# The two MLP weight transfers are issued at the first layer norm's turned tiles

## The edit

SyncE waits for the first turned tile of the first layer norm before it issues `aW1`, and for the second before it issues `aW2`. Nothing else differs; order, size and queue of the transfers stay.

```diff
             sp.wait_ge(proj_done, len(PROJ))        # short path; the other branch ends in load_self_attention()
...
+            sp.wait_ge(zt_done, 1)
             sp.dma_start(aW1[:], t["L0_attn_W1"].rearrange("(t p) n -> p t n", p=P)).then_inc(ld_aw1, 16)
-            sp.wait_ge(wout_done, TT)
+            sp.wait_ge(zt_done, TT)
             sp.dma_start(aW2[:], t["L0_attn_W2"].rearrange("(t p) n -> p t n", p=P)).then_inc(ld_aw2, 16)
```

## The program it belongs to

```python
x = x + xattn(ctx_1024, layernorm(x), mask, Wq, Wkv, Wout)

# self-attention layer, x being its layer-normed input
y = layer_norm(x, ln1_w, ln1_b)
x = x + cos_attention(y, W_Q, W_K, W_V, W_O)
y = layer_norm(x, ln2_w, ln2_b)
mlp = gelu(y @ W1 + b1) @ W2 + b2        # W1 256x1024, W2 1024x256, float32
x = x + mlp

x = x + experts(layernorm(x))            # 8 experts, the two best of each token
```

## Baseline

| what | value |
|---|---|
| time, median of 3 runs | 241.93 us (241.66 to 242.39) |
| the profiled execution's own time | 241.59 us |
| its span | 239.8 us |
| TensorE matmul (PE) busy | 232.7 us, 97% |
| TensorE weight load (PEld) busy | 197.4 us, 82% |
| VectorE / ScalarE / GpSimd busy | 130.8 / 114.8 / 58.7 us |
| chain that ended last, by engine | PE 95%, DMA 1%, issue 1%, DVE 1% |
| DMA | 27.51 MB, mean 115 GB/s over the span |

### One profiled run, no edit

The page is one execution under the profiler, slowest core; times in us unless marked ns, Lnnn a source line. Parts: engine busy times, 40 slices in busy tenths (PEclk is TensorE's granted clock), DMA queues, the critical chain, the costliest instruction groups (busy, mean ns, idle before and its releaser), DMA issues.

```text
span 239.8 us, 5239 instructions
## 1 busy us (share of the span) xinstructions
PE 232.7 (97%) x2032; PEld 197.4 (82%) x2032; DVE 130.8 (55%) x348; ACT 114.8 (48%) x262; POOL 58.7 (24%) x94
## 2 busy tenths in 40 slices
PE   7999999999999999999989999999999999999993
PEld 6899876787778777877865397999999999999992
DVE  3798655446543645356135652322547766858573
ACT  1459732332433233332224231765852869878670
POOL 1667445333344242441040001512200000000000
PEclk9999999999999999999999999999999999999999
DMA  5986000000000000009942514280037477988501
GB/s 132 353 289 209 0 1 3 3 0 0 3 3 0 4 0 3 0 0 183 351 111 73 178 28 150 46 300 8 3 107 241 163 260 281 327 287 273 168 0 48
DMA packets 20863, 27.51 MB, mean 115 GB/s; under 512 B 5464, under 2 KB 16480, under 8 KB 20832
## 3 DMA queue, kind: packets, MB, share of 16 engines
q1 hardware_dynamic: 20480, 26.88, 34.8%
q10 hardware_dynamic: 352, 0.22, 0.3%
HBM read 26.84 MB, written 0.26 MB: 113 GB/s over the span
## 4 chain that ended last, share of the span: by engine, by line
PE 95%; DMA 1%; issue 1%; DVE 1%; POOL 0%; DVEq 0%; SPq 0%; ACT 0%
PE bank L738 13%; PE bank L747 12%; PE bank L1121 11%; PE bank L1197 6%; PE bank L797 6%; PE bank L776 5%; PE bank L762 5%; PE bank L964 3%; PE bank L1062 3%; PE bank L1089 3%; PE bank L679 3%; PE bank L698 3%; PE bank L1096 3%; PE bank L1069 3%; PE bank L1203 3%; PE bank L1051 2%
## 5 line engine op out<-in xcount | busy, mean ns | idle before, releaser
L586 POOL TENSOR_SCALAR p_sb<-p_sb,rrec 128x320 f32<-128x320 f32 x30 | 32.2, 1084 | 49.8 <-DVE rrec L1665 49.8
L1332 ACT ACTIVATE p_sb<-s_sb,nmax_s 128x320 f32<-128x320 f32 x32 | 17.7, 555 | 40.1 <-DVE nmax_s L1651 40.1
L1121 PE MATMUL bank<-xg,eW 128*128 128x128 f32 x224 | 26.2, 275 | 0.0
L1121 PEld LDWEIGHTS bank<-xg,eW 128*128 128x128 f32 x224 | 25.6, 192 | 0.3 <-issue 0.3
L1680 DVE COPY v_ctx<-bank 128x512 f32<-128x512 f32 x16 | 11.1, 692 | 21.9 <-PE bank L747 21.9
L1651 DVE CUSTOM_DVE_ANT_0 s_sb<-bank,neg_mask 128x320 f32<-128x320 f32 x32 | 14.4, 488 | 10.4 <-PE bank L762 10.3
L1508 ACT ACTIVATE hT<-bank,vec_cols 128x128 f32<-128x128 f32 x56 | 17.8, 365 | 3.1 <-PE bank L1121 1.6
L1948 DVE TENSOR_TENSOR eW_low<-eW,eW_high 128x2048 fp32r<-128x2048 f32 x7 | 16.0, 2291 | 4.6 <-ACT eW_high L1514 4.6
L738 PE MATMUL bank<-xT_high,Wk_high 128*128 128x256 f32 x80 | 17.7, 302 | 0.0
L1322 ACT ACTIVATE kT<-bank 128x512 f32<-128x512 f32 x16 | 9.6, 602 | 14.8 <-PE bank L738 14.8
L776 PEld LDWEIGHTS bank<-ident,p_sb 128*128 128x128 f32 x96 | 10.3, 140 | 7.5 <-issue 7.4
(11 more groups left out here) (244 smaller groups left out, 485.1 us busy)
## 6 DMA issues: line engine op xcount, KB each, us to landing
eW<-in_L_ffn_W SPq DMA_DIRECT2D x16, 1024.0 KB, 5.7
aW<-in_L_attn_W SPq DMA_DIRECT2D x2, 1024.0 KB, 7.2
Wq<-in_L_xattn_Wq SPq DMA_DIRECT2D x2, 512.0 KB, 6.2
Wk<-in_L_xattn_Wkv SPq DMA_DIRECT2D x2, 512.0 KB, 7.4
keys<-in_ctx SPq DMA_DIRECT2D x4, 256.0 KB, 3.2
Wv<-in_L_xattn_Wkv SPq DMA_DIRECT2D x1, 1024.0 KB, 6.6
Wout<-in_L_xattn_Wout SPq DMA_DIRECT2D x1, 1024.0 KB, 8.6
aWV<-in_L_attn_W_V SPq DMA_DIRECT2D x2, 512.0 KB, 5.9
```

The lines of the kernel that those rows point to most:

```text
L586: pool.tensor_scalar(here, here, rrec[:, j:j + 1], None, ALU.mult).then_inc(p_scaled, 1)
L1121: last = pe.matmul(bank[f % 4][:, 0:tokens], eW1[k][:, d, f * P:(f + 1) * P], tokens_in[:, d, :], start=(d == 0), stop=(d == DT - 1))
L1332: act.activation(p_sb[:, b % 2, j, data_cols(b)], s_sb[:, j, :], ACT.Exp, bias=nmax_s[:, j:j + 1], scale=-1.0, accum_out=rsum[:, n:n + 1]) ...
```

## A guess before measuring

The prediction took TensorE to bound the kernel. The terms on the path summed to 0 us, leaving only second-order effects, so it forecast 241.9 us, with a range of 240.9 to 243.0 us.

## On the chip

The kernel now needs 0.63% less time.

The changed kernel takes 240.15 us (median of 7 runs, 239.97 to 240.93); the kernel before took 241.79 us beside it (7 runs, 241.46 to 242.57). The ratio is 0.9937, 95% interval 0.9911 to 0.9964: 1.6 us faster. The profiled execution took 240.15 us, with a span of 238.4 us against 239.8 us.

A forecast was written before the change was run, and what follows sets the result against it.

The forecast's parts named there:

- TensorE bounds the kernel; no transfer is waited for in this stretch: Chain of waits runs through TensorE for 95% of the span, passing through no transfer between cross attention and MLP.
- The weights land in time: Before the MLP: aW1 lands by about 132.7 us, aW2 by 135.5 us, leaving at least 17 and 12 us slack.
- On the path the sum is 0 us: Between cross attention and MLP: moving the two 1 MB transfers removes no work and changes the path by 0 us.
- some tenths: At the cross-attention branch's end: part of TensorE's 1.16 us gap returns if aW2's traffic slowed its instruction fetch.
- Taking traffic away from 115 to 119 us frees nothing large: In 115 to 119 us transfers moved 407 GB/s while TensorE was fully busy, so removing traffic gains nothing large.
- Slower, if the traffic now meets another fetch: Traffic at 124 to 135 us causes another gap like the 1.16 us one: 243.1 us; slower by over 0.3%, chance 0.13.

## Afterwards

### Why the prediction was wrong: the cost of the early transfer was not in the transfer's own wait

The change made the kernel 1.6 us faster (241.79 to 240.15 us, ratio 0.9937, interval 0.9911 to 0.9964), and the cause is this: the 1 MB transfer of the MLP's first weight, issued at 113.5 us, kept the DMA engines full at about 400 GB/s from 116.5 us, where they fall quiet without it, to about 119.5 us, just when the next blocks of code were due. These are 16 KB packets of the DMA queue that is, by inference, TensorE's. The first of two came at 119.2 us instead of 117.0 us, and TensorE stood still for 1.16 us at the end of its cross-attention branch, with its input already written. Issued later, the transfer no longer meets these fetches; the gap is gone and everything behind it starts 1.30 us earlier. That the early transfer makes the gap is shown by moving it alone; that it does so by way of the code blocks rests on their times, which grow with the gap in the profiled executions.

- **TensorE bounds the kernel; no transfer is waited for in this stretch: right.** The chain of waits runs through TensorE in both kernels.
- **The weights land in time: right.** Both land within 5.9 to 6.0 us of their issue, by 128.6 and 131.5 us, some 20 us before their first use at 148.4 and 152.3 us. TensorE doesn't wait for the first expert's weight either.
- **On the path the sum is 0 us: wrong, and this is the step that failed.** Only the wait for the moved data was summed. The sum had a second term, the 1.16 us that the profile called "issue". The prediction saw this gap, and named slowed code fetches as a possible cause, but charged them to the second transfer, issued at 122.4 us when the gap had begun, and sized what might come back at some tenths. With the second transfer alone moved the time did not change (241.93 us, ratio 0.9998); with the first alone moved it was 240.23 us, the full gain. The gap's cause lay ahead of it: the first code block was held up until 3 us before the gap began.
- **Taking traffic away from 115 to 119 us frees nothing large, as TensorE was fully busy then: wrong for the same reason.** TensorE was busy on code that it had; the blocks that came too late for 122.4 us were held up from 117 us on. With half of the early megabyte the gap was 0.39 us, with one megabyte 0.7 to 1.4 us, with two 2.41 us.
- **Slower, if the traffic now meets another fetch: it didn't happen.** No new gap stands in TensorE's rows between 122 and 165 us. With the transfer issued at 119.2 us, so that it moved right across the end of the branch, the kernel took 240.54 us without a gap. There the two code blocks had come before the traffic, and it did no harm.

That the mechanism is the transfer and not the edit itself was tested: one idle wait more in SyncE's program, with the transfers as before, gave 241.68 us (ratio 0.9997) and a gap of 1.44 us.

The Trainium skill, page "Runtime: NRT & Kernel Launch", section "Instruction fetch mechanics", tells that a branch to code outside the blocks fetched ahead stalls an engine. The trace agrees as to the place, the end of TensorE's branch. Whether it is the jump that asks for the two blocks isn't shown: without the early transfer they move at 117.0 and 119.2 us, 3 to 5 us before the first matmul behind the branch, and no gap appears.

What stays open: the trace gives the moment at which a code block moves, not when it was asked for, nor for which engine. So it isn't shown why a 16 KB block waits about 2 us behind bulk transfers rather than being let in between their packets, nor what TensorE does between the arrival of the blocks and its next matmul, 1.6 to 2.2 us after the later of the two.

### What to carry to other kernels

A short TensorE gap marked "issue" where a branch ends, with its input already written, is a reason to look at the DMA traffic of the five microseconds before it. If a large load has slack, it is worth a try to issue it so that it doesn't run in the microseconds before an engine reaches the end of a branch; here 1 MB at the wrong moment cost 1.3 to 1.6 us and was free 6 us later. A load that lands in time need not be free: what else its traffic delays is part of the sum.

### What the runs showed of the hardware

- Code blocks moved later beside bulk loads: with 1 MB issued early the first of the two moved at 118.7 to 119.6 us, with none at 117.0 to 117.3 us.
- An idle time of 2.41 us on TensorE was followed, 1.2 us after it had resumed, by a granted clock of 0.50 (1.2 GHz) for 3.4 us, and the work there took 1.6 us more than in the kernel before; after those of 0.39 to 1.44 us the clock stayed at 1.00. The gap itself had grown by 1.25 us; the median of the four executions stands 2.4 us above that of the kernel before (244.39 against 241.94 us). The kernel before may lose clock this way too: four of its 40 executions beside the experiments took 243.27 to 243.93 us at a mean granted clock of 0.990 to 0.992, the others at most 242.80 us at 0.995 or more. Whether the gap was longer in those four isn't known.
- The issue of the same 1 MB transfer `aWO` took SyncE between 2.1 and 3.6 us in otherwise equal stretches. Where the same 1 MB followed it early, the longer issue went with the longer gap (0.71 us with an issue of 2.15 us, 1.16 us with 3.26 us, 1.44 us with 3.58 us); that the one makes the other wasn't tested, and an issue of 3.33 us stood without a gap where no transfer followed early.
